# A four-layer transformer kernel: loops written out, an early begin of the late shared expert, and another order of the fused loop's head

**Trace summary.** One profiled execution on the slowest core, in us unless ns is written; L12 is line 12 of the kernel. 1 busy time (PEld: TensorE's weight loads), 2 busy tenths in 40 slices (PEclk: granted clock), 3 DMA queues, 4 the chain that ended last, 5 costly groups with the idle time before them and its releaser, 6 DMA issues.

```text
span 1866.6 us, 32573 instructions
## 1 busy us (share of the span) xinstructions
PE 1790.9 (96%) x10023; PEld 1413.0 (76%) x10024; DVE 1271.5 (68%) x3640; ACT 778.1 (42%) x1579; POOL 452.2 (24%) x678
## 2 busy tenths in 40 slices
PE   8999999989989997769999999999999999999998
PEld 5566666578867775558888888888888888888887
DVE  5787777467523334677787787878878778877843
ACT  2676777632233333444334334333433433443221
POOL 2455555515734443011001001100100100110000
PEclk9999999999999998879999999999999999999999
DMA  9920000002333332520220121022022112202210
GB/s 355 215 44 1 0 0 1 1 6 99 133 99 106 105 108 83 214 85 1 92 85 30 68 91 58 33 91 86 6 90 85 44 52 91 85 6 74 69 52 12
DMA packets 92160, 138.17 MB, mean 74 GB/s; under 512 B 18564, under 2 KB 76164, under 8 KB 91524
## 3 DMA queue, kind: packets, MB, share of 16 engines
q1 hardware_dynamic: 85124, 117.83, 20.0%
q0 software_dynamic: 6912, 18.92, 2.9%
HBM read 98.51 MB, written 38.22 MB: 73 GB/s over the span
## 4 chain that ended last, share of the span: by engine, by line
PE 44%; issue 39%; DVE 9%; POOL 4%; ACT 2%; DMA 1%; DVEq 0%; POOLq 0%; SPq 0%; ACTq 0%
PE bank L621 5%; PE bank L194 5%; PE bank L642 4%; PE bank L1343 4%; PE bank L570 3%; PE bank L203 2%; PE bank L1406 2%; PE bank L1301 2%; PE bank L1349 2%; PE bank L1331 2%; PE bank L581 2%; PE bank L1434 1%; PE bank L632 1%; PE bank L550 1%; PE bank L1413 1%
## 5 line engine op out<-in xcount | busy, mean ns | idle before, releaser
L194 PE MATMUL bank<-moe_xT,up_w 128*128 128x256 f32 x2304 | 546.1, 380 | 0.0
L194 PEld LDWEIGHTS bank<-moe_xT,up_w 128*128 128x128 f32 x2304 | 439.0, 191 | 59.9
L237 ACT ACTIVATE moe_silu<-bank 128x256 f32<-128x256 f32 x288 | 110.6, 384 | 567.1 <-PE bank L194 567.1
L203 PE MATMUL bank<-down_w,moe_hT 128*128 128x256 f32 x1152 | 302.5, 385 | 3.5 <-ACT moe_y L240 2.1
L203 PEld LDWEIGHTS bank<-down_w,moe_hT 128*128 128x128 f32 x1152 | 207.2, 190 | 35.3 <-issue 6.6
L1597 DVE TENSOR_REDUCE tops<-bank 128x4 f32<-128x1024 f32 (+1 forms) x96 | 117.5, 1224 | 56.6 <-PE bank L1343 54.4
L1496 ACT ACTIVATE probs<-bank 128x1024 f32<-128x1024 f32 x96 | 98.7, 1028 | 81.0 <-PE bank L1349 81.0
L336 POOL TENSOR_TENSOR moe_prstd<-moe_pmv,minus_half 128x2 f32<-128x2 f32 x16 | 12.2, 761 | 456.4 <-DVE moe_pmv L314 456.4
L304 DVE TENSOR_TENSOR moe_hT<-moe_silu,bank 128x256 f32<-128x256 f32 x256 | 107.7, 421 | 8.8
L303 DVE TENSOR_TENSOR moe_silu<-moe_silu,up_w 128x256 f32<-128x256 f32 x192 | 81.1, 422 | 44.7 <-ACT moe_silu L237 39.2
L1343 PE MATMUL bank<-kT,qT 16*128 16x256 f32 (+1 forms) x1024 | 110.6, 342 | 0.0
(11 more groups left out here) (312 smaller groups left out, 3298.3 us busy)
## 6 DMA issues: line engine op xcount, KB each, us to landing
up_w<-comb_rows SPq DMA_DIRECT2D x32, 768.0 KB, 5.5
m<-decay_rows SPq DMA_DIRECT2D x16, 1024.0 KB, 5.2
comb_got<-results SPq DMA_DIRECT2D x16, 768.0 KB, 7.7
moe_rows<-sorted_in SPq DMA_DIRECT2D x80, 128.5 KB, 2.1
sorted_in<-zero SPq DMA_DIRECT2D x10, 1024.0 KB, 10.4
down_w<-comb_rows SPq DMA_DIRECT2D x16, 512.0 KB, 8.3
up_w<-in_up SPq DMA_DIRECT2D x2, 3168.0 KB, 15.9
up_w<-in_up SPq DMA_DIRECT2D x2, 2304.0 KB, 12.4
```

The source lines that it names most:

```text
L194: last = mm(k.bank[:, UP_BANK + i % 3, half * S:(half + 1) * S], m.w_up[:, c, at + half * m.inter:at + (half + 1) * m.inter], m.xT[:, par, ...
L203: last = mm(k.bank[:, SUM_BANK, j * D:(j + 1) * D], m.hT[:, i % 3, j * P:(j + 1) * P], m.w_down[:, m.expert(i), :], start=(i == 0 and j == ...
L237: nc.scalar.activation(m.silu[:, i % 3, :], k.bank[:, UP_BANK + i % 3, 0:S], ACT.Silu).then_inc(m.silu_ready, 1)
```

**Old kernel.**

| | us |
|---|---|
| median of 3 executions | 1866.9 (1865.74 to 1873.28) |
| the profiled execution's own time | 1868.38 |
| its span in the trace | 1866.6 |
| TensorE matmul busy | 1790.9 (96%) |
| VectorE busy | 1271.5 (68%) |
| ScalarE busy | 778.1 (42%) |
| GpSimd busy | 452.2 (24%) |
| mean granted TensorE clock | 0.983 of full speed |

**Computes.**

```python
x = x + _layernorm(_L0_attn_ref(_layernorm(x)))   # attention, 16 heads, 4 KV heads, RoPE, causal
x = x + _layernorm(_L0_ffn_ref(_layernorm(x)))    # 16 experts of width 176, top 2, plus a shared one of 352
x = x + _layernorm(_L1_attn_ref(_layernorm(x)))   # Mamba-2: in-projection, 4-tap conv, scan over time, gate, out-projection
x = x + _layernorm(_L1_ffn_ref(_layernorm(x)))    # 16 experts of width 128, top 8 by sigmoid, plus a shared one of 256
# inside _L1_attn_ref
dt = jax.nn.softplus(dt + dt_bias); A = -jnp.exp(A_log); dA = jnp.exp(dt * A)
h = h * dA_t[:, :, None, None] + (dt_t[:, :, None] * x_t)[..., None] * B_t[:, None, None, :]   # each time step
y = jnp.einsum('bhpn,bn->bhp', h, C_t)
```

**Change tried.** All loops are written out, so that no step has a register for its index. The blocks are 79 instead of 80. Part of the shared expert of sequence 14 (norm, transposes, three up products, two of the three gatings) is put behind and between the steps of the last block. The scaling of the output weights and the preparation of A move ahead of the blocks. The head and the first period of the fused loop get lists of their own; the first two `up` steps and the first `h` of the second period stand in the first. The expert weights of the second layer are loaded in two parts.

```diff
-SLOTS = 80
+SLOTS = 79
+FILLED = 80
...
-    with eng.Fori(0, layer.turns) as it:
...
+def block_steps():
+    for b in (0, 1):
+        yield "fetch", b
+    yield "turn_x", 0
+    yield "up", 0
+    for b in range(SLOTS):
+        if b + 1 < SLOTS:
+            yield "turn_x", b + 1
+        if b + 2 < SLOTS:
+            yield "fetch", b + 2
+        if b == SLOTS - 1:
+            yield "late_norm", b
+        if b > 0:
+            yield "down", b - 1
+        yield "turn", b
+        if b + 1 < SLOTS:
+            yield "up", b + 1
+    yield "late_turn", SLOTS - 1
+    yield "down", SLOTS - 1
+    yield "late_up", SLOTS - 1
...
+        if what == "late_turn":
+            pe.wait_ge(m.by_ready, SLOTS - 1)
+            late_step("l_turn", EARLY, EARLY % 2, 0)
+        if what == "late_up":
+            for c in range(m.shared_chunks):
+                if c == m.shared_chunks - 1:
+                    pe.wait_ge(m.by_ready, SLOTS)
+                late_step("l_up", EARLY, EARLY % 2, c)
...
+    for f in range(FT):
+        last = v.tensor_scalar(ssm.w_out[:, f, :], ssm.w_out[:, f, :], ssm.norm_w[:, f:f + 1], None, ALU.mult)
+    last.then_inc(ssm.w_out_ready, 1)
...
+        if what == "late_norm":
+            late_step("l_norm", EARLY, EARLY % 2, 0)
+        if what == "late_up":
+            for c in (0, 1):
+                late_step("l_h", EARLY, EARLY % 2, c)
...
+    def taken(self, t, what, i):
+
+        order = (("bcdt", 0), ("feat", 0), ("feat", 1)) if t == 0 else (("feat", 0), ("feat", 1), ("bcdt", 0))
+        return 3 * t + order.index((what, i)) + 1
...
+    FIRST_HEAD = (
+        ("c_fetch", 0, 0), ("experts", 0, 0), ("l_norm", 1, 0), ("l_h", 0, 2), ("c_sum", 0, 0), ("l_down", 0, 0), ("c_sum", 0, 1),
+        ("l_turn", 1, 0), ("l_up", 1, 0), ("c_norm", 0, 0), ("c_fetch", 1, 0), ("norm", 0, 0), ("norm", 0, 1), ("turn_x", 0, 0),
+        ("bcdt", 0, 0), ("turn_dt", 0, 0), ("dt", 0, 0), ("table", 0, 0), ("one_plus", 0, 0), ("feat", 0, 0), ("table", 0, 1),
+        ("dt", 0, 1), ("dt", 0, 2), ("table", 0, 2), ("turn_dA", 0, 0), ("decay_out", 0, 0), ("feat", 0, 1),
+        ("decay_in", 0, 0), ("experts", 0, 1), ("c_sum", 1, 0), ("c_sum", 1, 1), ("conv", 0, 0), ("l_up", 1, 1), ("l_h", 1, 0),
+        ("conv", 0, 1), ("gate", 0, 0), ("l_up", 1, 2), ("l_h", 1, 1), ("conv", 0, 2), ("gate", 0, 1), ("l_h", 1, 2),
+        ("conv", 0, 3), ("l_down", 1, 0), ("silu", 0, 0), ("c_norm", 1, 0), ("turn_c", 0, 0), ("norm", 1, 0), ("turn_c", 0, 1),
+        ("norm", 1, 1), ("turn_x", 1, 0), ("xdt", 0, 0),
+    )
+
+    FIRST_PERIOD = (
+        ("gmat", 0, 0), ("scan", 0, 0), ("weight", 0, 0), ("c_fetch", 2, 0), ("feat", 1, 0), ("scan", 0, 1), ("weight", 0, 1),
+        ("feat", 1, 1), ("scan", 0, 2), ("weight", 0, 2), ("ymm", 0, 0), ("scan", 0, 3), ("weight", 0, 3), ("bcdt", 1, 0),
+        ("gating", 0, 0), ("turn_dt", 1, 0), ("ymm", 0, 1), ("square", 0, 0), ("dt", 1, 0), ("conv", 1, 0), ("gating", 0, 1),
+        ("square", 0, 1), ("table", 1, 0), ("out", 0, 0), ("one_plus", 1, 0), ("table", 1, 1), ("conv", 1, 1), ("gate", 1, 0),
+        ("dt", 1, 1), ("gate", 1, 1), ("post", 0, 0), ("post", 0, 1), ("m_norm", 0, 0), ("m_norm", 0, 1), ("dt", 1, 2),
+        ("m_turn", 0, 0), ("conv", 1, 2), ("m_logits", 0, 0), ("m_exp", 0, 0), ("table", 1, 2), ("turn_dA", 1, 0),
+        ("decay_out", 1, 0), ("up", 0, 0), ("m_route", 0, 0), ("m_turn_c", 0, 0), ("comb_out", 0, 0), ("decay_in", 1, 0),
+        ("conv", 1, 3), ("up", 0, 1), ("h", 0, 0), ("silu", 1, 0), ("turn_c", 1, 0), ("c_sum", 2, 0), ("turn_c", 1, 1),
+        ("c_sum", 2, 1), ("c_norm", 2, 0), ("comb_in", 0, 0), ("comb_in", 0, 1), ("norm", 2, 0), ("xdt", 1, 0), ("norm", 2, 1),
+        ("turn_x", 2, 0),
+    )
...
     def head(self):
-        a, b = range(EARLY, B)
-        yield "c_fetch", 0, 0, 0
-        for what, t, i in (("l_norm", a, 0), ("l_turn", a, 0), ("l_up", a, 0), ("c_sum", 0, 0), ("l_up", a, 1), ("c_sum", 0, 1),
-                           ("l_up", a, 2), ("l_h", a, 0), ("c_norm", 0, 0), ("l_h", a, 1), ("c_fetch", 1, 0),
-                           ("experts", 0, 0), ("norm", 0, 0), ("l_h", a, 2), ("l_norm", b, 0), ("norm", 0, 1),
-                           ("l_down", a, 0), ("turn_x", 0, 0), ("l_turn", b, 0), ("feat", 0, 0), ("l_up", b, 0), ("feat", 0, 1),
-                           ("l_h", b, 0), ("l_up", b, 1), ("bcdt", 0, 0), ("l_h", b, 1), ("turn_dt", 0, 0),
-                           ("dt", 0, 0), ("table", 0, 0), ("conv", 0, 0), ("one_plus", 0, 0), ("table", 0, 1), ("l_up", b, 2),
-                           ("dt", 0, 1), ("conv", 0, 1), ("dt", 0, 2), ("table", 0, 2),
-                           ("gate", 0, 0), ("conv", 0, 2), ("gate", 0, 1), ("turn_dA", 0, 0), ("decay_out", 0, 0), ("l_h", b, 2), ("conv", 0, 3),
-                           ("silu", 0, 0), ("decay_in", 0, 0), ("l_down", b, 0), ("c_sum", 1, 0), ("c_sum", 1, 1),
-                           ("c_norm", 1, 0), ("turn_c", 0, 0), ("turn_c", 0, 1),
-                           ("norm", 1, 0), ("norm", 1, 1), ("turn_x", 1, 0), ("xdt", 0, 0)):
+        a = EARLY
+        for what, t, i in self.FIRST_HEAD:
+            t += a if what[:2] == "l_" else 0
             yield what, t, t % 2, i
-        yield from self.period(0, 0)
+        for what, t, i in self.FIRST_PERIOD:
+            yield what, t, t % 2, i
         yield "l_end", B, 0, 0
-        yield from self.period(1, 1)
+        early = {("up", 0, 0), ("up", 0, 1), ("h", 0, 0)}
+        for what, t, par, i in self.period(1, 1):
+            if (what, t, i) not in early:
+                yield what, t, par, i
...
-            load_experts()
-        ssm(what, *at)
...
+            load_experts(at[2])
```

More of the change, by code:

```diff
@@ L34, in __init__ @@
     def __init__(self, eng, sem):
-        self.eng, self.sem, self.count, self.turns = eng, sem, 0, 0
+        self.eng, self.sem, self.count = eng, sem, 0
     def link(self, ins):
@@ L39, in link @@
         self.count += 1
-        self.eng.wait_ge(self.sem, self.count + self.turns)
+        self.eng.wait_ge(self.sem, self.count)
 def own_wait(k, eng):
@@ L159, in step @@
             pe.wait_ge(m.xn_ready, t + 1)
-            if not isinstance(t, int) or t + 1 < SEQS:
+            if t == 0:
+                pe.wait_ge(ssm.gate_ready, 4)
+            elif t + 1 < SEQS:
                 pe.wait_ge(ssm.xtok_ready, 2 * t + 4)
@@ L175, in step @@
             pe.wait_ge(m.comb_ready, t + 1)
-            if not isinstance(t, int) or t + 2 < SEQS:
+            if 0 < t < SEQS - 2:
                 pe.wait_ge(ssm.xT_ready, t + 3)
@@ L370 @@
 assert SLOTS >= (2 * TILES * P + E * (P - 1)) // P
[L373 to L395, removed]
 CHOSEN = 12
@@ L462, in __init__ @@
         self.ups = EARLY * self.shared_chunks
-        self.blocks = Steps(SLOTS, block_tile, ("fetch0", "fetch1", "turn_x", "up"), ("down",), 4, ROWS)
         self.zeroed = k.sem("moe0_zeroed")
@@ L535, in wait_finished @@
     def wait_finished(self, eng):
-        for kept in self.kept:
-            eng.wait_ge(kept, self.SCATTERED + 16 * SLOTS // RESULTS)
+        for r, kept in enumerate(self.kept):
+            eng.wait_ge(kept, self.SCATTERED + 16 * ((SLOTS - r + RESULTS - 1) // RESULTS))
         for par, stored in enumerate(self.stored):
@@ L593, in sparse_tensor, with load_expert, block @@
     pe.wait_ge(m.table_ready, 1)
[L597 to L609, removed]
+    experts, late_step = {}, late_tensor(k, k.late, pe)
+    def load_expert(b):
+        experts[b] = pe.value_load(m.table[0:1, b:b + 1], min_val=0, max_val=E - 1)
+    for b in (0, 1):
+        load_expert(b)
+    def block(what, b):
+        par, row = b % 2, b % ROWS
         if what == "turn_x":
@@ L615, in block @@
         if what == "up":
-            expert = expert_of(b, 1)
             pe.wait_ge(m.xT_ready, EARLY + b + 1)
@@ L621, in block @@
                 last = nc.tensor.matmul(k.bank[:, 2 + par, 0:2 * inter], m.xT[:, par, c, :],
-                                        cols(m.w_up[:, c, :], expert, 2 * inter), start=(c == 0), stop=(c == KD - 1))
+                                        cols(m.w_up[:, c, :], experts[b], 2 * inter), start=(c == 0), stop=(c == KD - 1))
             last.then_inc(m.up_full, 1)
-            if begun(b):
-                expert_of(b - 1, 0)
-            place[0] += 1
         if what == "turn":
@@ L635, in block @@
         if what == "down":
-            expert = expert_of(b, -1)
             pe.wait_ge(m.hT_ready, b + 1)
@@ L642, in block @@
                 last = nc.tensor.matmul(k.bank[:, 6 + par, 0:D], m.hT[0:m.half, par, c, :],
-                                        w_down[0:m.half, bass.ds(expert * 2 * D + c * D, D)],
+                                        w_down[0:m.half, bass.ds(experts[b] * 2 * D + c * D, D)],
                                         start=(c == 0), stop=(c == 1))
             last.then_inc(m.y_full, 1)
-            if not isinstance(b, int) or b + 2 < SLOTS:
-                expert_of(b + 2, 1)
```

(123 more changed lines are left out.)

14 lines of the change are left out of this document (5 added, 9 removed).

**Outcome.** New time over old: 0.9895, so faster.

The changed kernel took 1850.78 us (median of 5, 1847.2 to 1855.82) where the kernel before took 1871.37 us (median of 5, 1865.74 to 1873.34): a ratio of 0.9895, 95% interval 0.9874 to 0.9916, or 16 to 24 us less. The forecast was 1856 us in a range of 1845 to 1864, 11 us under the 1866.9 us known then. Ratios here are taken over all runs of a comparison, so they differ a little from the quotient of two medians. The profiled execution took 1847.2 us, its span is 1845.4 us; that is 21.2 us under the span before.

A forecast was written before the change was run, and what follows sets the result against it. It took TensorE to bound the last loop, and an all-engine chain with TensorE half idle to bound the stretch from blocks' end to first expert product. 2.5 + 4 + 3.5 + 1 = 11 us gave 1856 us, range 1845 to 1864.

The forecast's parts named there:

- the head and the block, 11 us: Blocks' end to fused loop's first period: 2.5 us block, 4 early begin, 3.5 order, 1 first period.
- Written-out loops "can return almost nothing": Last loop: TensorE is busy 159.53 of 160 us, so writing that loop out gains almost nothing.
- One block fewer, 2.5 us: Block loop: blocks follow each other by 2.49 us, so dropping one saves 2.5 us.
- The early begin of sequence 14's shared expert, 4 us: Blocks' end: normalisation and up products run during last scatter and first fetch, not before the first combine; 4 us.
- The new order, 3.5 us in the head and 1 us in the first period: Head: B/C/dt product ahead of both feature products, 3.5 us; first period: router brought forward, 1 us.
- The forecast's limit: Head: decays should arrive before needed; VectorE's convolution, second combine and xdt then become the limit.
- That scan was forecast 10 us earlier: Head: first scan some 10 us earlier in all, block and early begin included; order itself about 3.5 us.
- the first period would hand back most of what the router gains: First period: two taps, third combine and its normalisation must still run; 3.41 us of expert products merely move; 1 us counted.
- The two ways to a worse time: Instruction fetching costs TensorE 1%, 17 us, end 1873; or expert weights slow the first combine fetch, end 1861; slower: 0.07.

**Why the forecast was right, and which step of it was wrong.**

The forecast said 1856 us, 11 us less, in a range of 1845 to 1864; the change gave 1850.78 us, a ratio of 0.9895 (0.9874 to 0.9916), some 20 us less. The traces put 9.5 us of that on the two loops that were written out, 6.4 us on the head of the fused loop, 2.8 us on the block that is gone and the rest on TensorE's clock. The forecast had the head and the block, 11 us, where these gave 9.2 us, and nothing for the loops. It came out within its range because the range reached down to 22 us less, and not because its sum was right: that is luck in part.

**Written-out loops "can return almost nothing": wrong, and the largest single term.** The forecast took TensorE's busy share of 159.53 of 160 us as proof that the fused loop had no time to give. With nothing changed but the two loops written out, the kernel took 1856.99 us, a ratio of 0.9949 (0.9933 to 0.9965). The period of the fused loop fell from 66.17 to some 65.62 us, 6.6 us in the changed kernel over the stretch from the third to the 273rd expert product, and attention gave 2.9 us: 9.5 us where the forecast had none. The main cause is VectorE's register work. With VectorE's loops alone written out the kernel took 1858.31 us (again 0.9949) with periods of 65.70 us; with TensorE's alone 1867.23 us (0.9988) with periods of 66.10 us. In one pass of the old loop, two periods, VectorE's sequencer ran 194 register operations of 8.35 us between its own instructions. Where a chain from one norm to the next runs on VectorE, they lengthen it (8.31 against 7.83 us), and TensorE waits at two places of it, 0.39 us for a gated expert row and 0.16 us for the normalised rows: together the 0.55 us of the period, while all its other products keep their distances. A busy share near 100% hid this, as overlapping matrix products whose modelled durations (380 ns) exceed their pitch (216 ns) still look busy when one starts up to 0.16 us late.

What TensorE's own loop cost is little: 0.07 of the 0.55 us per period, and 1.0 of the 2.9 us in attention when it alone was written out. The Trainium skill, page "Advanced Engine Details and Errata", section "Engine Queue Depths", gives TensorE a queue of 64 instructions and VectorE one of 8. That would fit TensorE's sequencer doing its register work further ahead; no run here shows the queues themselves. The section "Control Flow Timing" of the same page of the Trainium skill puts a compare-and-branch at about 108 ns; by that the ten passes (four in attention, six in the fused loop) would cost some 1.1 us, an estimate, while the measured cost of the loops is 9.5 us. The branch is the small part, and the trace has it at 0.22 us on TensorE and 0.06 us on VectorE, once a pass.

**One block fewer, 2.5 us: right.** The stretch of the blocks fell from 197.34 to 194.55 us, 2.8 us.

**The early begin of sequence 14's shared expert, 4 us: the saving was there and was lost again.** With the old order put back and the early begin kept, the third expert product came 110.94 us after the last block's SiLU, before the change 111.06 us: 0.1 us won. Up to the normalisation of sequence 0's rows for the scan layer, which came 2.3 us earlier behind a fetch that began 1.7 us later, some 4.0 us had been saved. But of that later fetch 1.4 us are the blocks' last scatter, which landed after 3.78 instead of 2.42 us. And TensorE, idle for 11.52 us, did the twelve output products ahead of sequence 0's transposes in 5.46 instead of 2.87 us, at a granted clock of 0.50 instead of 1.00. The page "TensorE: Matmul & The Clock Gate" of the Trainium skill, section "Part 1: The HAM clock gate", says that the throttled state is the default and that activity releases it; these two rows agree, with a factor of 1.9.

**The new order, 3.5 us in the head and 1 us in the first period: too small.** It is worth 4.6 us up to the first scan and 1.7 us behind it, 6.3 us in all (110.94 to 104.63 us). It is also what makes the early begin pay: sequence 14's last gating and output products now run while the first combine is being fetched and summed, so that sequence 0's transposes start 21.0 us after the last block's SiLU instead of 25.3 us with the old order. The forecast's limit was right: the fetch of the decays is gone from the chain of waits, and in its place VectorE's xdt, after the convolution and the second combine, stands right ahead of the first scan. That scan was forecast 10 us earlier, block and early begin included; these gave 7.7 us (2.8 us of the block, 4.9 us behind it). That the first period would hand back most of what the router gains was right: the first expert product came 24.8 us earlier, the third 14.6 us, and 8.1 us of both lie ahead of the last block's SiLU.

**The two ways to a worse time did not show.** The first was that fetching the written-out instructions would slow TensorE by 1%, 17 us: with its loops alone written out the kernel was no slower (0.9988, 0.9975 to 1.0000), and over the whole kernel the fetched instruction bytes rose only from 1.41 to 1.91 MB. The second was that the expert weights, asked for behind the first combine's fetch, would slow it: it landed 4.31 us after its issue, 4.28 us before the change. The second combine's fetch did take 8.80 instead of 4.47 us, but VectorE took it up only 2.76 us after it had landed.

One delay in the head was in no term of the forecast: the last scatter of the blocks landed 3.67 us after its issue with the change, 3.78 us with the old order put back, and 2.42 to 2.44 us in the other four traces. The traces show what goes with it. In all six, each of the 88 scatters of results that took over 2.5 us overlapped a transfer that brought instructions, as both these last ones did (16 KB, 1.2 and 1.3 us long); the 348 that met none landed within 2.41 to 2.49 us. That the transfer holds the scatter up was not tried by moving it, and writing out the loops is not shown to have put it there: with the loops alone written out the last scatter landed in 2.44 us.

Some 3 us of the 21.2 between the two profiles are half-clock stretches of TensorE in attention that come and go between executions; what brings them stays open.

**What to carry to other kernels.**

Where an engine's busy share is near 100% with modelled ends, compare the period of the loop with the sum of its work, and look for waits of a few tenths of a microsecond at the place where a chain on another engine ends. A loop's price here was not its branch (0.06 us a pass on VectorE) but the register operations that indexed addresses and computed wait values put between the instructions of the engine that carries the chain: write out that engine's walk first (it alone gave 5.7 of 6.6 us in the fused loop). And work moved away from an engine's idle stretch may slow what remains there, as the twelve products did here (5.46 instead of 2.87 us), so move the order with it.

**What the runs showed of the hardware that was not expected.**

A loop on VectorE with 194 register operations in 132 us cost 0.47 us per period of 66 us, 86% of the loops' price there, though VectorE was busy only some 80% of the time. A scatter of 2.4 us took up to 4.6 us when a transfer of instructions overlapped it, and never over 2.5 us otherwise. And the same program can differ by 9 us from one execution to the next: the kernel with only its loops written out ran at 1856.2 to 1857.0 us seven times and at 1864.2 to 1866.3 us three times. The profile of a long run points to TensorE's clock. Its window near the end of attention has a granted clock of 0.54 over 14 us:

```profile
339.00:353.00 14.00, 13.56 (x77) 6.54 (x71) 4.75 (x9) 6.84 (x12) 4.45 (x7) 0.54 0.00 1
```

It was at half clock there for 13.7 us, and for another 17.1 us in three stretches up to the first blocks, 30.7 us in all; the profile with VectorE's loops alone written out has 13.7 us from the same point on. The long run's first block's SiLU came at 531.5 instead of 523.6 us, 8 us later. The other two long runs were not profiled, but their mean granted clock agrees: 0.977 to 0.978 in the three long runs, 0.983 to 0.985 in the seven short ones.
